# Third GAT layer of a two-part graph network: row normalisation computed inside the layer

### Which function is being tuned?

```python
h = jnp.maximum(_layernorm(x, axis=-1), 0.0)      # (x - mean) / sqrt(var + 1e-5)
g = h
for m in range(3):                                # GAT layers
    g = g + jax.nn.sigmoid(_gat_conv(g, src, dst, Ws[m], att_src[m], att_dst[m], bias[m], n))
x = x + g
h = jnp.maximum(_layernorm(x, axis=-1), 0.0)      # the normalisation that the change moves
x = x + _L1_gnn_ref(edge_index, h, edge_weight, ...)
```

### What was edited?

The third GAT layer gets the normalisation as steps of its own, and the pass behind it is gone. TensorE now adds the own row and the raw row by two identity matmuls of 512 columns into one bank (`join_rows`), and ScalarE adds a half while reading that bank; VectorE's addition of the raw rows (`final_rows`) is gone. VectorE takes statistics of every group and, once per seven groups, computes mean, variance and inverse root (a shift, a subtraction and three Newton steps) on tiles of 128x28. ScalarE normalises the rows (`normalise`), and SyncE stores them to the table beside the store to `mid_rows`. The ring of new rows grows from 4 to 12 buffers in that layer, the raw rows are loaded three groups earlier, and the store of the rows comes one group earlier. In the first two layers only lags change: `dot` from 25 to 24, `copy_back` from 24 to 23, `copy_dots` from 26 to 24 and `store_dots` from 27 to 25; the index load stands ahead of the load of the own scalars in all three.

```diff
+NEWTON = 3
...
+            XN = SG + 5 if last_layer else 4
...
-                xm = of_ring(f"g{l}_xm", 4, c=c2) if last_layer else None
+                if last_layer:
+                    hn = of_ring(f"g{l}_hn", 3, c=c2)
+                    es = of_ring(f"g{l}_es", 2, (P, SG, U, NF), c=c2)
+                    st = of_ring(f"g{l}_st", 2, (P, SG * U, 6), c=c2)
+                    ms = of_ring(f"g{l}_ms", 2, (P, 4, SG * U), c=c2)
...
-                                ready(v, final, g - 3)
+                                ready(v, normed, g - XN + 1)
+                                if g >= XN:
+                                    landed(v, rl_, g - XN)
...
-                        def final_rows(g):
+                        def norm(ins):
+                            n_norm[0] += 1
+                            ins.then_inc(norm_step, 1)
+
+                        def norm_seen():
+                            v.wait_ge(norm_step, n_norm[0])
+
+                        def stats(g):
+                            s, i = g // SG, g % SG * U
                             v.wait_ge(new, g + 1)
-                            landed(v, xl, g)
-                            left(v, rl_, g)
-                            V.tensor_tensor(xm[g % 4][:, :, :], xn[g % 4][:, :, :], xr[g % 4][:, :, :], ALU.add)\
-                             .then_inc(final, 1)
+                            for u in range(U):
+                                norm(V.bn_stats(st[s % 2][:, i + u, :], xn[g % XN][:, u, :]))
+
+                        def scales(g):
+                            if g not in ends:
+                                return
+                            s = g // SG
+                            t, (a_, b_, y_, f_) = st[s % 2], (ms[s % 2][:, k, :] for k in range(4))
+                            mask = es[s % 2][:, :, :, LASTM].rearrange("p g u -> p (g u)")
+                            landed(v, rl, s)
+                            ready(v, normed, SG * (s - 1))
+                            norm_seen()
+                            norm(V.tensor_tensor(a_, t[:, :, 1], t[:, :, 4], ALU.subtract))
+                            norm(V.tensor_tensor(b_, t[:, :, 2], t[:, :, 5], ALU.add))
+                            norm(V.tensor_tensor(f_, t[:, :, 1], t[:, :, 4], ALU.add))
+                            norm_seen()
+                            norm(V.tensor_tensor(a_, a_, a_, ALU.mult))
+                            norm(V.tensor_scalar(b_, b_, 1.0 / C, EPS, ALU.mult, ALU.add))
+                            norm_seen()
+                            norm(V.scalar_tensor_tensor(out=b_, in0=a_, scalar=0.25, in1=b_, op0=ALU.mult, op1=ALU.add))
+                            norm_seen()
+                            norm(V.tensor_scalar(y_.bitcast(i32), b_.bitcast(i32), 1, None, ALU.logical_shift_right))
+                            norm_seen()
+                            norm(V.tensor_scalar(y_.bitcast(i32), y_.bitcast(i32), -1.0, float(0x5F3759DF), ALU.mult, ALU.add))
+                            norm_seen()
+                            for k in range(NEWTON):
+                                norm(V.tensor_tensor(a_, y_, y_, ALU.mult))
+                                norm_seen()
+                                norm(V.scalar_tensor_tensor(out=a_, in0=a_, scalar=-0.5, in1=b_, op0=ALU.mult, op1=ALU.mult))
+                                norm_seen()
+                                norm(V.scalar_tensor_tensor(out=y_, in0=a_, scalar=1.5, in1=y_, op0=ALU.add, op1=ALU.mult))
+                                norm_seen()
+                            norm(V.tensor_tensor(y_, y_, mask, ALU.mult))
+                            norm_seen()
+                            norm(V.scalar_tensor_tensor(out=f_, in0=f_, scalar=-0.5, in1=y_, op0=ALU.mult, op1=ALU.mult))
+                            marks["scales", s] = n_norm[0]
+
                         flat(GE, [(6, logits), (7, arguments), (8, sum_carry), (9, columns), (5, source_dots), (17, add_self),
                                   (6, max_carry), (7, sums), (8, shares), (19, sum_edges), (22, new_rows)]
-                             + ([(23, final_rows)] if last_layer else []))
+                             + ([(22, stats), (22, scales)] if last_layer else []))
...
-                            ready(sp, final, g - 3)
+                            ready(sp, joined, g - 3)
...
-                            sp.wait_ge(final if last_layer else new, g + 1)
+                            sp.wait_ge(new, g + 1)
                             to = mid_rows if last_layer else tables[l + 1]
-                            sp.dma_start(group_rows(to, g), (xm if last_layer else xn)[g % 4][:, :, :])\
+                            sp.dma_start(group_rows(to, g), xn[g % XN][:, :, :])\
                               .then_inc(rl_[g % 4], 16)
+
+                        def load_records(g):
+                            if g % SG:
+                                return
+                            s = g // SG
+                            if s >= 2:
+                                sp.wait_ge(norm_step, marks["scales", s - 2])
+                            with nc.allow_non_contiguous_dma("records of a chain's groups"):
+                                sp.dma_start(es[s % 2][:, :, :, :].rearrange("p g u f -> p g (u f)"),
+                                             records[s * SG:(s + 1) * SG, :, :].rearrange("g p w -> p g w")).then_inc(rl[s % 2], 16)
+
+                        def store_normed(g):
+                            sp.wait_ge(normed, g + 1)
+                            sp.dma_start(group_rows(tables[LAYERS], g), hn[g % 3][:, :, :]).then_inc(ns[g % 3], 16)
 
                         def store_dots(g):
                             sp.wait_ge(dots_out, g + 1)
                             sp.dma_start(dots[:, g * P * U:(g + 1) * P * U], dt[g % 2][:, :]).then_inc(dl[g % 2], 16)
-                        flat(GE, [(0, load_own_scalars), (0, load_indices), (6, store_own_scalars), (8, load_scalars),
+                        flat(GE, [(0, load_indices), (0, load_own_scalars), (6, store_own_scalars), (8, load_scalars),
                                   (9, store_decays), (17, load_decays), (15, load_own)]
-                             + ([(20, load_raw), (24, store_rows)] if last_layer
-                                else [(23, store_rows), (27, store_dots)]))
+                             + ([(17, load_raw), (20, load_records), (23, store_rows), (31, store_normed)] if last_layer
+                                else [(23, store_rows), (25, store_dots)]))
...
+                        def join_rows(g):
+                            landed(pe, ol, g)
+                            landed(pe, xl, g)
+                            ready(pe, half, g)
+                            T.matmul(flat_banks[4], lhsT=ident[:, :], rhs=xo[g % OR][:, :, :].rearrange("p u c -> p (u c)"),
+                                     start=True, stop=False)
+                            T.matmul(flat_banks[4], lhsT=ident[:, :], rhs=xr[g % 4][:, :, :].rearrange("p u c -> p (u c)"),
+                                     start=False, stop=True).then_inc(joined, 1)
...
-                             + ([] if last_layer else [(23, turn_back), (25, dot)]))
+                             + ([(19, join_rows)] if last_layer else [(23, turn_back), (24, dot)]))
...
-                            landed(a, ol, g)
+                            if last_layer:
+                                a.wait_ge(joined, g + 1)
+                            else:
+                                landed(a, ol, g)
                             ready(a, new, g - 2)
-                            S.activation(xh[g % 3][:, :, :], xo[g % OR][:, :, :], ACT.Copy, bias=0.5).then_inc(half, 1)
+                            S.activation(xh[g % 3][:, :, :], banks[4][:, :, :] if last_layer else xo[g % OR][:, :, :],
+                                         ACT.Copy, bias=0.5).then_inc(half, 1)
...
+                        def normalise(g):
+                            s = g // SG
+                            if g % SG == 0:
+                                a.wait_ge(norm_step, marks["scales", s])
+                            left(a, ns, g)
+                            for u in range(U):
+                                i = g % SG * U + u
+                                last = S.activation(hn[g % 3][:, u, :], xn[g % XN][:, u, :], ACT.Relu,
+                                                    bias=ms[s % 2][:, 3, i:i + 1], scale=ms[s % 2][:, 2, i:i + 1])
+                            last.then_inc(normed, 1)
                         flat(GE, [(7, weights), (16, scale), (20, add_half), (21, gate)]
-                             + ([] if last_layer else [(24, copy_back), (26, copy_dots)]))
+                             + ([(30, normalise)] if last_layer else [(23, copy_back), (24, copy_dots)]))
...
-        def mid_norm_pass():
-
-            un = 7
...
-        mid_norm_pass()
```

(41 more changed lines are left out.)

### What did one profiled run look like?

One profiled execution on the slowest core, in us unless ns is written; L12 is line 12 of the kernel. 1 busy time (PEld: TensorE's weight loads), 2 busy tenths in 40 slices (PEclk: granted clock), 3 DMA queues, 4 the chain that ended last, 5 costly groups with the idle time before them and its releaser, 6 DMA issues. The chain is left out here.

```text
span 6473.2 us, 107753 instructions
## 1 busy us (share of the span) xinstructions
PE 4916.0 (76%) x23310; PEld 2999.1 (46%) x23310; DVE 4478.8 (69%) x12803; ACT 3646.3 (56%) x7987; POOL 4303.5 (66%) x4317
## 2 busy tenths in 40 slices
PE   4999999999975467847883666069989997767775
PEld 2666666666641134424442444046656664333332
DVE  6888888888747678858885898856645554444443
ACT  4999999999857556636662444843323332333332
POOL 4777777787840277647747774057767775777777
PEclk9999999999988879868895555589999998999998
DMA  6888888878755467647664777867767774444443
GB/s 195 272 277 281 275 283 274 268 232 242 212 153 199 151 180 208 192 118 204 203 188 140 227 231 227 265 205 222 222 201 236 235 235 140 134 126 127 124 125 92
DMA packets 889007, 1314.27 MB, mean 203 GB/s; under 512 B 294246, under 2 KB 347207, under 8 KB 882091
## 3 DMA queue, kind: packets, MB, share of 16 engines
q1 hardware_dynamic: 745906, 1077.42, 50.3%
q0 software_dynamic: 142688, 232.29, 16.0%
HBM read 660.03 MB, written 654.88 MB: 203 GB/s over the span
## 5 line engine op out<-in xcount | busy, mean ns | idle before, releaser
L1314 POOL DMA_INDIRECT g_xs<-table,g_gi x1176 | 1230.8, 1047 | 870.2 <-issue 353.2
L1642 POOL DMA_INDIRECT n_xs<-table,n_gi x1176 | 1213.7, 1032 | 728.4 <-DMA n_gi<-lookups 364.0
L1785 DVE TENSOR_TENSOR_SCAN n_dT<-n_km,n_dT,bank 128x512 f32<-128x512 uint8 x291 | 372.5, 1280 | 1008.5 <-PE bank L1670 991.1
L1745 ACT ACTIVATE n_eT<-bank,edge_b 128x512 f32<-128x512 f32 x294 | 202.3, 688 | 811.0 <-PE bank L1687 811.0
L708 PE MATMUL bank<-n_zT,wn 128*128 128x512 f32 (+1 forms) x1176 | 542.4, 597 | 79.3 <-issue 72.7
L689 PE MATMUL bank<-n_xT,gat_w 128*128 128x512 f32 (+1 forms) x1176 | 543.9, 598 | 22.1 <-ACT n_xT L758 19.2
L1653 POOL DMA_INDIRECT out_dram<-n_xn,n_eo x392 | 429.2, 1095 | 123.8 <-issue 115.5
L629 POOL DMA_INDIRECT node_map<-p_es x392 | 403.5, 1029 | 119.6 <-issue 114.1
L624 POOL DMA_INDIRECT p_rows<-in_x_dram,p_es x392 | 396.6, 1012 | 124.8 <-issue 113.8
L657 POOL DMA_INDIRECT p_lk<-node_map,p_gi x392 | 395.1, 1008 | 123.5 <-issue 106.6
L862 DVE COPY n_ro<-bank 128x512 f32<-128x512 f32 (+1 forms) x392 | 252.7, 685 | 315.2 <-PE bank L718 279.8
(11 more groups left out here) (253 smaller groups left out, 12478.9 us busy)
## 6 DMA issues: line engine op xcount, KB each, us to landing
table<-n_ro SPq DMA_DIRECT2D x768, 256.0 KB
g_gb<-decays SPq DMA_DIRECT2D x294, 256.0 KB
n_xd<-table SPq DMA_DIRECT2D x294, 256.0 KB
table<-g_xn SPq DMA_DIRECT2D x196, 256.0 KB
g_xo<-table SPq DMA_DIRECT2D x196, 256.0 KB
edge_feats<-n_eT SPq DMA_DIRECT2D x196, 256.0 KB
table<-n_xn SPq DMA_DIRECT2D x196, 256.0 KB, 3.1
n_ea<-edge_feats SPq DMA_DIRECT2D x196, 256.0 KB
```

What stands on the lines that cost most here:

```text
L1314: q.indirect_dma_start(out=xs[g % XR][:, u, :], out_offset=None, in_=tables[l], in_offset=bass.IndirectOffsetOnAxis(ap=gi[g % 6][:, 0, u:u ...
L1642: q.indirect_dma_start(out=xs[g][:, u, :], out_offset=None, in_=tables[L], in_offset=bass.IndirectOffsetOnAxis(ap=gi[g][:, u, slot_word:sl ...
L1785: V.tensor_tensor_scan(in_order(dT[g][:, :]), kept(g), in_order(flat_banks[1]), 0.0 if begins(g) else carry(dT[g.before(1)]), ALU.mult, AL ...
```

### How fast was the old version?

| quantity | value |
|---|---|
| time, median of 3 runs | 6477.63 us (6475.39 to 6485.35) |
| the profiled execution's own time | 6474.73 us |
| its span | 6473.2 us |
| TensorE (PE) busy | 4916.0 us, 76% |
| VectorE (DVE) busy | 4478.8 us, 69% |
| GpSimd (POOL) busy | 4303.5 us, 66% |
| ScalarE (ACT) busy | 3646.3 us, 56% |
| DMA | 1314.27 MB, mean 203 GB/s |

### Faster or slower?

The kernel now needs 2.7% less time.

The changed kernel takes 6299.9 us (median of 4 runs, 6293.46 to 6304.68) against 6476.51 us before (median of 4, 6462.84 to 6485.35). The ratio is 0.9729, with a 95% interval of 0.9712 to 0.9746: 177 us less. The forecast was 6378 us with a range of 6335 to 6430 us. The direction was right, and the gain was 1.8 times the forecast one (177 us against 99).

A forecast was written before the change was run, and what follows sets the result against it. The prediction took VectorE to bound the third layer: 210 us for the pass, less 70 for longer groups and 13 for the end, gives 127; TensorE takes back half of 48, leaving about 100. Forecast 6378 us, range 6335 to 6430.

The forecast's parts named there:

- Leaving out the pass saves 210 us, and 13 us of normalisation hang behind the end: After the third layer: the serial pass of 210 us goes; normalising the last seven groups adds 13 us at the end.
- VectorE has 5.0 us of work a group before and 5.7 after, and sets the layer's pace: Third layer: VectorE bounds it; 0.68 us a group goes, 0.86 of statistics and 0.5 of small operations come.
- With the same half microsecond of idle time a group takes 6.2 us: Third layer: idle time stays beside VectorE's 5.7 us, so a group takes 0.7 us more, 70 us over 98 groups.
- TensorE takes back 24 us: Third layer: a third of the time at 1.2 GHz, groups 1.5 us longer there; 48 us, half hidden by slack.
- The rival of the prediction: Third layer: clock stays at 1.2 GHz, groups take 7.7 us, layer grows 216 us, kernel about 6495 us; slower given 0.04.
- The addition taken off VectorE saves its busy time, 66 us: Third layer: removing the raw rows' addition takes 0.68 us a group off VectorE, 66 us over 98 groups.
- The shorter lags of the first two layers should change under 10 us: First two layers: the shorter lags were expected to change the time by less than 10 us.

### Why the gain was larger than predicted

The main cause of the measured outcome is that the separate pass was almost pure serial time, while in the layer that took its work over VectorE had been waiting for gathered rows and could do much of the new work in that time. From the layer's last scan to the first load of message passing the kernel takes 30.1 us instead of 220.1, which is 190 us less, and the layer pays 35.2 us for that from first to last scan. With the pass alone left out and its store made in the layer, one run took 6282.0 us against 6473.3.

- **Leaving out the pass saves 210 us, and 13 us of normalisation hang behind the end: right.** That is 197 us in all; the stretch lost 190.0. Without any normalisation it lost 204.2, so the hanging end costs 14 us.
- **VectorE has 5.0 us of work a group before and 5.7 after, and sets the layer's pace: the sizes right, the pace right only afterwards.** Statistics take 0.87 us a group (forecast 0.86), small operations 0.19 us each, and VectorE is 97% busy in the changed layer. In the kernel before, GpSimd's gathers held the layer: from the layer's first to its last, 556.2 us, GpSimd waited 1.5 us and spent the rest on the gathers and the 0.3 us between two of them. VectorE, 90% busy between first and last scan, waited for their rows. The prediction doesn't look at GpSimd.
- **"With the same half microsecond of idle time a group takes 6.2 us": this step failed.** The idle time was kept as a constant of the layer. It was VectorE's wait for the gather stream, 46.8 us from first to last scan, and work that VectorE has to do anyway can be done while the rows come in. In the changed kernel the wait between the scans is 3.0 us. With the statistics and Newton steps added and nothing else changed, 131 us of work cost 87.3 us of layer, and the wait fell to 3.0 us as well.
- **TensorE takes back 24 us: this failed too, by the inference from the clock to the pace.** The clock came as forecast (0.84 to 0.86 of full speed in the layer, forecast 0.82). But I took it that in the time at the 1.2 GHz level each group would be held up by TensorE. In the changed kernel VectorE waited 0.2 us for TensorE between first and last scan, at a granted clock of 0.85 and with TensorE busy 446 of 572 us. With the addition alone moved to TensorE (and the raw rows loaded three groups earlier for it), the layer took 488.3 us against 485.2 with no addition at all: 3 us. The granted clock was 0.89 from 3550 to 3790 us in that run, where it was 0.52 without any addition. The rival of the prediction (the clock stays low, each group takes 7.7 us, 6495 us) did not occur.
- **The addition taken off VectorE saves its busy time, 66 us: the number somewhat high, and the way another.** Left out, it saved 51.6 us of layer. VectorE's busy time between the scans fell by 55.4 us and not by 66, as an addition of 0.68 us overlaps its neighbours on the engine. And the layer got shorter because the gathers did: their stream took 512.0 us instead of 556.2. With the same addition kept, at the same duration, and only its second operand read from a PSUM bank instead of SBUF, the layer already got 31.4 us shorter and the stream 31.0 us. The addition held up the gathers: at the same offset a gather took 2.27 us with both operations on two SBUF operands beside it and 1.47 us with one, against 0.94 us undisturbed. So a good part of VectorE's wait for rows was made by VectorE's own addition. The Trainium skill has such a rule, in "SBUF — State Buffer", section "Who interferes with whom": a VectorE instruction with two SBUF inputs contends with a GpSimd instruction that reads SBUF, because its second input comes through the shared read interface. The gathers here read their indices from SBUF, and the trace agrees, with the 2.27, 1.47 and 0.94 us; beside operations of only 128 columns with two SBUF operands the gathers took 1.00 us in the mean.
- **"The shorter lags of the first two layers should change under 10 us": too low.** The third layer's first scan comes 12.5 us earlier. With these lags and the order of the index load changed alone, the kernel took 6454.0 us against 6472.2, 18 us less, and 15.8 us of it stand at the two seams between layers: SyncE stores the last dots sooner and asks for the next layer's indices sooner.

The layer's own account, from first to last scan: VectorE's busy time grew by 67.7 us (forecast 70), the short pauses between its operations by 11.5 us (not forecast), its wait for gathered rows fell by 43.8 us (forecast 0), and its waits for TensorE went from 0.4 to 0.2 us (forecast 24 more). That makes the 35.2 us, against the 94 forecast.

The single edits point the same way: 536.8 us, plus 87.3 for the statistics, minus 48.5 for the addition moved to TensorE, is 575.6 us, and 572.0 were measured. This leaves little for the larger ring, the ScalarE work and the extra store together. It is an argument and not a test, since both edits act on the same wait and need not add up. Over the whole kernel the forecast was 103 us before rounding and the profiled executions differ by 178.9: 59 us from the layer, 12.5 from the seams, 7 against it from the pass, and 11.6 from the message-passing passes.

That last term stays open. Message passing took 2212.6 us in the changed kernel's profile, and 2217.3 to 2224.2 us in those of the kernel before and of the six experiments, with the same code. No run isolates it; it may be scatter between executions.

### What carries over to other kernels?

A pass that loads rows only to transform and store them again is worth its whole serial time, and its price in the pass before need not be its busy time. First ask what the idle time of the busiest engine waits for, and whether another engine runs without a pause: if so, that one sets the pace, and the busiest engine can take work up to its wait. Then look at whether an operation lengthens the thing that is later waited for. A PSUM operand in place of an SBUF one, or another engine, can be worth more to the kernel than to the engine that ran the operation. Where work moves to TensorE, look at whether anything waits for it before its price is added: here 2.4 us of matmuls a group, moved there alone, cost a layer of 98 groups 3 us in all.

### What did the hardware show that was not expected?

- Indirect gathers on GpSimd, 0.94 us undisturbed, took 1.47 us beside one VectorE operation of 128x512 float32 with two SBUF operands and 2.27 us beside two in a row. Gathers that began during the addition took 1.25 us in the mean with its second operand in SBUF and 0.94 us with it in PSUM. Over the stretch from 3550 to 3790 us the mean was 1.153 us with two such operations a group back to back, 1.060 with one of them reading PSUM and 1.004 with that one left out.
- TensorE's granted clock was 0.52 without any addition and 0.89 with two matmuls of 512 float32 columns a group more: 171 us busy of 240 became 199 in the same stretch, with 28% more matmul instructions, and the layer took 3 us longer.
- A layer at a DMA share of 0.78 took a second store of 256 KB a group (229 to 272 GB/s) with its scans 0.8 us longer, in the one run that shows it.
